# Four neighbouring nodes on one partition in a normalised graph product

### What is the reference?

```python
# x (8, 2048, 64), adj (8, 2048, 2048), U (2048, 16), w_scale (1,), all f32
Ws = 0.5 * (W + swapaxes(W, -1, -2))          # W is adj
A = sigmoid(U @ U.T)
K = Ws * A[None]
deg = maximum(K.sum(axis=-1), 1e-12)
d = rsqrt(deg)
K = K * d[:, :, None] * d[:, None, :]
y = x + w_scale * einsum('bnm,bmc->bnc', K, x)
out = (y - mean(y)) / sqrt(var(y) + 1e-5)     # over the last axis
```

### What was edited?

Before, node 128t + p of a square lay on partition p; after, partition p holds nodes 4p to 4p + 3. A row of x or of the output on one partition is then 4 x 64 floats, 1 KB, in place of 256 B. The blocks that TensorE transposes are every fourth column of a row (a stride of 16 B), and the transposed bank, which holds four blocks one after the other, is read by VectorE and ScalarE across the blocks (a stride of 512 B) so that columns come out in node order. Four of the six lower squares are loaded whole into their own place in K; two still go through L, in halves by row tiles. The product groups of square row 2 and the first of row 3 move to step 47. In the last pass a table of its own orders the products, the last group but one is cut in two, and the deviation of the first half is issued ahead of the second half's copy. Some small operations move by a few steps.

```diff
-    HALVES = [(R, S, h) for R in range(NS) for S in range(R + 1, NS) for h in range(2)]
+    HALVES = {(0, 2, 0): (0, 1), (0, 2, 1): (1, 1), (0, 3, 0): (2, 1), (0, 3, 1): (1, 2)}
+    OF_SLOT = [max(n for i, n in HALVES.values() if i == slot) for slot in range(NL)]
...
-    GROUP_AT = [26, 29, 33, 37, 45, 45, 48, 54]
+    GROUP_AT = [26, 29, 33, 37, 47, 47, 47, 54]
...
+    LAST_PRODUCTS = [(1, 1, 1, 0, W), (6, 2, 0, 0, W), (12, 3, 0, 0, W), (13, 2, 1, 0, 2), (14, 2, 1, 2, W), (18, 3, 1, 0, W)]
...
-    SUM_AT, ROOT_AT, INVERT_AT, SCALE_AT = [18, 28, 35, 43], [21, 29, 36, 45], [20, 28, 36, 43], [16, 29, 41, 45]
+    SUM_AT, ROOT_AT, INVERT_AT, SCALE_AT = [18, 27, 35, 43], [20, 30, 37, 44], [19, 29, 40, 46], [14, 26, 40, 45]
...
+        def by_tile(row):
+            return row.rearrange("p (m t) -> p t m", t=W)
+        def from_tile(row, t):
+            return row.rearrange("p (m t) -> p m t", t=W)[:, :, t:W]
+        def upto_tile(row, t):
+            return row.rearrange("p (m t) -> p m t", t=W)[:, :, 0:t]
+        def in_order(bank, w):
+            return bank.rearrange("p (t m) -> p m t", t=w)
...
-        adj_v = adj.rearrange("b (s t p) m -> b s p t m", t=W, p=P)
-        x_v = x.rearrange("b (t p) c -> b p t c", p=P)
-        out_v = out.rearrange("b (t p) c -> b p t c", p=P)
+        adj_v = adj.rearrange("b (s p t) m -> b s p t m", t=W, p=P)
+        x_v = x.rearrange("b (s p t) c -> b p s (t c)", t=W, p=P)
+        out_v = out.rearrange("b (s p t) c -> b p s (t c)", t=W, p=P)
...
             def load_pair(b, R, S):
-                load_half(b, R, S, 0)
+                if (R, S, 0) in HALVES:
+                    load_half(b, R, S, 0)
+                    load_half(b, R, S, 1)
+                else:
+                    load_square(b, S, R)
                 load_square(b, R, S)
-                load_half(b, R, S, 1)
...
-                act.activation(K[:, S, I, t, 0:P * w], MB[:, j % NMB, 0:P * w], ACT.Copy,
+                act.activation(upto_tile(K[:, S, I, t, :], w), in_order(MB[:, j % NMB, 0:P * w], w), ACT.Copy,
...
-                bank = FB[:, f % NFB, at:at + P * w]
-                own = K[:, I, S, t, CH - P * w:CH]
+                bank = in_order(FB[:, f % NFB, at:at + P * w], w)
+                own = from_tile(K[:, I, S, t, :], W - w)
...
-                        if I < S:
-                            lower = block_of(L[:, i % NL, k, :], t % 2)
+                        if (I, S, 0) in HALVES:
+                            lower = L[:, HALVES[I, S, k // 2][0], k % 2, :]
+                        elif I < S:
+                            lower = K[:, S, I, k, :]
                         else:
-                            lower = block_of(K[:, S, S, t + k, :], t)
-                        last = pe.transpose(block_of(FB[:, f % NFB, at:CH], k), lower, ident[:, :])
+                            lower = K[:, S, S, t + k, :]
+                        last = pe.transpose(block_of(FB[:, f % NFB, at:CH], k), by_tile(lower)[:, t, :], ident[:, :])
...
-                    last = pe.transpose(block_of(MB[:, j % NMB, :], k), block_of(K[:, I, S, k, :], t), ident[:, :])
+                    last = pe.transpose(block_of(MB[:, j % NMB, :], k), by_tile(K[:, I, S, k, :])[:, t, :], ident[:, :])
...
             def batch(b, first, last):
                 for s in range(NF):
-                    if not first:
+                    if last:
+                        for step, R, k, t0, t1 in LAST_PRODUCTS:
+                            if step == s:
+                                products(b - 1, R, k, t0, t1)
+                    elif not first:
```

### Where does the old version spend its time?

How to read it: one execution, slowest core, us unless ns; L and a number is a source line. 1 busy time by engine, 2 the same in 40 slices (tenths; PEclk the granted TensorE clock), 3 DMA queues, 4 the chain that set the end, 5 groups by cost and what they waited for, 6 DMA issues and landing times.

```text
span 512.5 us, 11465 instructions
## 1 busy us (share of the span) xinstructions
PE 495.8 (97%) x3271; PEld 313.4 (61%) x3274; DVE 349.5 (68%) x922; ACT 272.6 (53%) x889; POOL 214.5 (42%) x189
## 2 busy tenths in 40 slices
PE   8989999999999999999999999999999999999991
PEld 7557565666657556575747556665747566665530
DVE  4758665677847775677847776667847777577416
ACT  5898443674626545564627545564627555365500
POOL 2233304175523924275432934257340935247200
PEclk9999999999999999999999999999999999999997
DMA  8799959999799979999699997999699996995111
GB/s 245 232 369 340 378 184 277 359 292 368 218 336 342 372 266 269 338 346 367 190 319 346 373 315 225 332 344 376 194 306 348 367 365 178 341 335 208 41 43 41
DMA packets 145088, 147.14 MB, mean 287 GB/s; under 512 B 54960, under 2 KB 104112, under 8 KB 145072
## 3 DMA queue, kind: packets, MB, share of 16 engines
q1 hardware_dynamic: 145072, 146.95, 89.0%
HBM read 142.74 MB, written 4.19 MB: 287 GB/s over the span
## 4 chain that ended last, share of the span: by engine, by line
PE 94%; ACT 2%; DVE 2%; issue 0%; POOL 0%; POOLq 0%; DVEq 0%
PE Y L737 44%; PE FB L689 25%; PE MB L714 20%; PE Y L654 1%; PE Y L656 1%; PE MB L724 1%; PE Y L630 1%; ACT A L411 1%; ACT K L424 1%; DVE HY L578 0%; DVE HY L580 0%; DVE HY L572 0%; DVE sq_sum L582 0%; DVE total L574 0%; DVE HY L586 0%
## 5 line engine op out<-in xcount | busy, mean ns | idle before, releaser
L737 PE MATMUL Y<-K,Z 128*64 128x512 f32 x1024 | 231.9, 598 | 0.0
L424 ACT ACTIVATE K<-MB 128x512 f32<-128x512 f32 (+3 forms) x288 | 149.4, 524 | 93.4 <-PE MB L714 91.7
L337 POOL TENSOR_TENSOR K<-K,A 128x512 f32<-128x512 f32 x96 | 121.9, 1277 | 140.0 <-DVE K L518 139.4
L518 DVE TENSOR_TENSOR FB<-FB,K 128x512 f32<-128x512 f32 (+1 forms) x224 | 126.9, 580 | 60.5 <-PE FB L689 58.2
L737 PEld LDWEIGHTS Y<-K,Z 128*64 128x64 f32 x1024 | 68.5, 136 | 124.1 <-issue 124.1
L714 PE MATMUL MB<-ident,K 128*128 128x128 f32 x960 | 140.6, 273 | 1.0 <-ACT K L424 1.0
L525 DVE CUSTOM_DVE_ANT_0 K<-FB,A 128x512 f32<-128x512 f32 (+1 forms) x224 | 126.4, 575 | 7.7
L689 PE MATMUL FB<-ident,L 128*128 128x128 f32 x768 | 113.4, 275 | 0.3 <-DVE deg_parts L525 0.2
L714 PEld LDWEIGHTS MB<-ident,K 128*128 128x128 f32 x960 | 111.1, 140 | 3.0 <-issue 2.6
L689 PEld LDWEIGHTS FB<-ident,L 128*128 128x128 f32 x768 | 87.5, 140 | 27.2 <-issue 18.6
L518 DVE TENSOR_TENSOR K<-FB,K 128x512 f32<-128x512 f32 x96 | 66.0, 687 | 51.7 <-PE FB L689 51.5
(11 more groups left out here) (67 smaller groups left out, 209.5 us busy)
## 6 DMA issues: line engine op xcount, KB each, us to landing
K<-in_adj SPq DMA_DIRECT2D x80, 1024.0 KB, 9.0
L<-in_adj SPq DMA_DIRECT2D x96, 512.0 KB, 6.8
Z<-in_x SPq DMA_DIRECT2D x32, 128.0 KB, 7.0
HY<-in_x SPq DMA_DIRECT2D x8, 512.0 KB, 8.8
out<-HY SPq DMA_DIRECT2D x7, 512.0 KB, 4.8
out<-HY SPq DMA_DIRECT2D x2, 256.0 KB, 2.6
K<-in_L_gnn_U SPq DMA_DIRECT2D x1, 128.0 KB, 3.0
ws<-in_L_gnn_w_scale SPq DMA_DIRECT2D x1, 0.5 KB, 3.7
```

Of the source, the lines that this page charges most:

```text
L337: pool.tensor_tensor(K[:, I, S, t, :], K[:, I, S, t, :], A[:, a_at[n]:a_at[n + 1]], ALU.mult).then_inc(pool_joined, 1)
L424: act.activation(K[:, S, I, t, 0:P * w], MB[:, j % NMB, 0:P * w], ACT.Copy, accum_out=deg_parts[:, W * S + t, part:part + 1]).then_inc(mir ...
L518: dve.tensor_tensor(goal, bank, own, ALU.add).then_inc(add_done, 1)
L737: last = pe.matmul(Y[C * h:C * (h + 1), k, :], Z[:, W * R + t, :], K[:, R, 2 * k + h, t, :], start=(R == 0 and t == 0), stop=(R == NS - 1 ...
```

### What were the times without the change?

| what | value |
|---|---|
| median of 3 executions | 513.19 us (512.95 to 513.32) |
| the profiled execution | 514.33 us, span 512.5 us |
| TensorE busy (PE) | 495.8 us, 97% |
| weight loads (PEld, run beside PE) | 313.4 us, 61% |
| VectorE (DVE) | 349.5 us, 68% |
| ScalarE (ACT) | 272.6 us, 53% |
| GpSimd (POOL) | 214.5 us, 42% |
| DMA | 147.14 MB, mean 287 GB/s, 145,088 packets, 54,960 of them under 512 B |
| chain that ended last | 94% TensorE |

### What happened to the run time?

The kernel now needs 7.7% more time.

The kernel with the change takes 552.75 us (552.14 to 553.52), the kernel before 513.26 us: a ratio of 1.077, 95% interval 1.075 to 1.078. It is slower by 39.5 us. The profiled execution spans 551.2 us, before 512.5 us, 38.7 us more.

A forecast was written before the change was run, and what follows sets the result against it. The prediction took TensorE to bound a steady batch, with the strided load hidden at no cost; 5 us off at the end, from 513.26 us before, gave 508 us, 80% range 502 to 520.

The forecast's parts named there:

- The strided weight load: Transposes of a steady batch: loading every fourth float of a row stays hidden behind the work on either side.
- the way to a slower end: Some 2,050 transposes: strided load no longer hides, 140 ns each in place of 110, 61 us more, about 569 us; slower 0.33.
- Loads in place: Lower squares loaded in place wait for products of the batch before: perhaps a few tenths of a us in some batches.
- The end: Last pass: most of VectorE's 5.8 us on the first output half falls under 7.0 us of second-half products; 5 us off.
- A steady batch: From the third batch on: TensorE binds, busy for all of 64 us, with as many matmuls and transposes after the change.
- VectorE: Steady batch, transposed banks read with a long stride: busy 45.0 of 64 us, can take about a third more before binding.
- The longer rows: Rows of x: they relieve the DMA queues, but these set no end, so no time was credited.

### Why was the prediction wrong?

The forecast was 508 us, faster, by a shorter end; the kernel took 552.75 us, slower by 39.5 us. The main cause is the stride in the weights of the transposes, about 23 of the 39.5 us by the estimate below; the order of the DMA queue adds 12 us and a later first batch nearly 5 us.

**The strided weight load was expected to stay hidden, at no cost; this is the step that failed, and the main cause.** A load of 128 columns with a stride of 16 B is recorded with 211 ns where a contiguous one has 140 ns, and four transposes take 0.48 us in place of 0.44. With this stride alone put into 200 of the 264 transposes of each batch, the kernel before rose from 514.1 to 531.48 us, by 17.4 us, or 10.9 ns for each strided transpose; scaled to all 264 that is an estimate of 17.4 x 264/200 = 23 us. The warning stood in the trace before: a load record of 140 ns beside a spacing of 110 ns per transpose, with TensorE at 64.0 of 64 us. Here a load longer than the spacing overlapped with its neighbours, and still did not grow for nothing. The prediction also named the way to a slower end, a strided load that no longer hides, with the right mechanism and the wrong size: 30 ns per transpose and 569 us, where about 11 to 12 ns came. Its some 2,050 transposes leave out the 64 transposes of the products; there are 8 x 264 = 2,112.

The Trainium skill, "SBUF — State Buffer", section "Door 1: The DMA port swizzle", says that SBUF has lines of 16 bytes and that an access which crosses to a new line pays. By that each float of a load with a stride of 16 B lies on a new line; the trace agrees that such a load is dearer, 211 against 140 ns, though no run here shows the lines themselves. The same passage gives four fp32 as a stride that is free; the measured loads at just this stride were not, and the measurement decides. "TensorE: Matmul & The Clock Gate" of the Trainium skill, section "Back-to-back issue gap", has the spacing of a stream of load and matmul pairs set by both; the trace agrees, as with nothing changed but the stride of the loads four transposes went from 0.44 to 0.48 us.

**Loads in place were expected to cost a few tenths of a us in some batches; they cost 1.7 us in each, 12 us in seven batches, by the order that they gave the queue.** A square is a 512 x 512 block of a batch's matrix, named by its row and column. Square (1, 0), now loaded into its own place, may be loaded only when a product group of the batch before is done with that place, and the queue is in order: square (0, 1), x, the halves of square (2, 0) and square (0, 2) stood behind it, though their places were free earlier, and square (0, 2) landed late. TensorE then idled for 1.4 us of 64. With that one load moved behind square (0, 1), x and the two halves, and nothing else, the kernel fell from 552.75 to 542.01 us, the time from batch to batch fell from 63.62 to 61.90 us, and TensorE was busy for 64.0 of 64 us. The idle time is most of these 1.7 us; the rest was not located. The mechanism was named, but I looked at the square that waits and not at the loads behind it.

**The end was to give 5 us, as most of VectorE's work on the first half would fall under products of the second; it gave 1.3 to 1.5.** The prediction took 48 product matmuls for all that the end had. The timeline of TensorE in the kernel before shows the last group behind them:

```profile
485.97 10.52 PE L737 MATMUL Y<-K,Z 128*64 128x512 f32 x48
497.19 0.66 PE L724 MATMUL FB<-ident,HY 128*128 128x128 f32 x4 [0.70 <-ACT HY L435]
...
497.78 3.65 PE L737 MATMUL Y<-K,Z 128*64 128x512 f32 x16
```

That group already ran beside VectorE's work on the first half, and so was absent from the chain. The end of the chain after:

```profile
526.61 8.73 PE Y L775 x40
535.35 0.68 PE FB L762 x4
536.02 5.33 PE Y L775 x24
...
542.81 0.70 DVE HY L605
...
547.93 0.69 DVE HY L621
```

Now the first half is done beside the products, as forecast, but all 64 matmuls come before the second half can start. TensorE's stretch on this path is 14.7 us (526.61 to 541.35) in place of 10.5, so 4.3 us of the 5.8 us of VectorE's work that left the path are lost again. From the first of these products to VectorE's last operation it is 22.0 us (526.61 to 548.62), before 23.5 us (486.04 to 509.52).

**What held.** A steady batch was expected to be bound by TensorE, and but for the 1.4 us of 64 it was. VectorE, which now reads the transposed banks with a long stride, was expected not to bind, and does not: its 128x512 add took 695 ns before and after. The longer rows were expected to relieve the DMA queue without gain. Packets fell from 145,088 to 81,600 and the time that they took from 89.0% of 512.5 us to 75.9% of 551.2 us, 456 to 418 us; this gave no time, as TensorE had been busy for all of a steady batch before.

**The sum.** From one batch to the next (a period) it is 58.59 us in the kernel before and 61.90 us in the changed kernel with that load moved, 3.3 us more. In the kernel before with the stride alone, 200 strided transposes of a batch made 2.37 us; scaled to 264 that is 3.1 of the 3.3 us. The queue's order adds 1.7 us. Seven periods make 23 + 12 = 35 us, the first batch 4.7, the end -1.3: 38.7 us within rounding, the difference of the two profiled spans (551.2 and 512.5 us).

The cause of the 4.7 us of the first batch was read from the traces and not tried alone. There the queue waited 18.1 us with the second half of square (3, 0), which may be loaded only after all transposes of square (2, 0), and square (0, 3) behind it was issued at 29.07 us. The DMA share from 24 to 32 us is 0.26, before 1.06. VectorE then waited 6.5 us for square (0, 3), and TensorE stood idle for 2.5 us ahead of the transposes of square (3, 0). The stride has little part in it: with the stride alone the first batch was 0.25 us later than before, and with contiguous weights in 200 of 264 transposes of the changed kernel it was no earlier.

### What carries over to other kernels?

Where TensorE is busy all the time, the layout of the weights of a transpose can be on the critical path, as it was here: look at the record of the load beside the spacing of the transposes, and do not count on a load that is longer than the spacing (here 140 beside 110 ns) to grow for nothing. When a load in an in-order queue gets a later release, check the loads behind it, and put those that are free ahead of it. Work that is missing in the chain of waits may run beside it: count the instructions at the end of the timeline, so that an overlap is not credited twice.

### What was not expected of the hardware?

A read of PSUM with a stride of 512 B cost VectorE nothing at full width (695 ns for 128x512 both times) nor ScalarE (597 and 595 ns). The narrow pieces of the diagonal squares did get dearer: VectorE's 128x128 add from 289 to 389 ns, ScalarE's 128x128 copy from 270 to 408 ns. A piece of 128 columns comes from a single block, so its bank is still read without a stride; what is strided there is the operand of the add, or the output of the copy, in SBUF (every fourth float).

After the 2.5 us in which TensorE had nothing to do in the first batch, its granted clock fell: it is 0.79 on average from 32 to 40 us and 0.50 from 34 to 36 us, the lower of its two levels, 1.2 in place of 2.4 GHz. Four transposes at 34.69 us take 0.85 us where they take 0.47 before and behind. The kernel before, without that gap, shows 1.00 in the same stretch.

```profile
29.75 2.54 issue
...
34.69 0.85 PE FB L727 x4
...
37.54 0.47 PE FB L727 x4
```
